# One ring of weight buffers in the second phase, and a product of two weights built in pieces in the opening

## The edit

In the opening, W_q and W_k come in four pieces each (two of the eight row blocks), with a semaphore for each pair of pieces. The first six groups of A grow side by side in six banks (the four of `pb` and the two of `pv`): for each row block, TensorE issues one matmul for each of the six. The other ten groups follow one after the other. The statistics of sub-block 0 move from ahead of A to behind group 10, on TensorE and ScalarE alike. The second x is issued when the last piece of W_q and W_k has landed.

In the second phase, the two rings become one of seven buffers (the same memory), filled in the order of use; a unit waits for the last use of the unit seven before it. The first product of an `f2` group waits for its first unit at its start and for its second unit at its fifth matmul.

```diff
--- before.py
+++ after.py
@@ -99,7 +99,8 @@
         s_lncol = sem("s_lncol")
         s_mexp = sem("s_mexp")
         s_x = [sem("s_x0"), sem("s_x1")]
-        s_w = {n: sem("s_" + n) for n in ("wq", "wk", "wv", "wg", "wo")}
+        s_w = {n: sem("s_" + n) for n in ("wv", "wg", "wo")}
+        s_wqk = [sem(f"s_wqk{c}") for c in range(4)]
         s_stg = [sem(f"s_stg{j}") for j in range(3)]
         s_wst = [sem("s_wst0"), sem("s_wst1")]
         s_xm = sem("s_xm")
@@ -190,9 +191,12 @@
                     src = bass.AP(x_t, j * SUB + 2 * c * 128 * T, [[T, 128], [128 * T, 2], [1, SUB]])
                     e.dma_start(xf[j % 2][:, 2 * c:2 * c + 2, :], src).then_inc(s_x[j % 2], 16)
 
-                for j in (0, 1):
-                    for c in range(4):
-                        load_x(j, c)
+                for c in range(4):
+                    load_x(0, c)
+
+                e.wait_ge(s_wqk[3], 32)
+                for c in range(4):
+                    load_x(1, c)
 
                 def load_unit(k):
 
@@ -226,8 +230,10 @@
                 e.wait_ge(s_xm, 16 * nsub)
 
             def gpsimd1(e):
-                e.dma_start(wqn, bass.AP(wq_n, 0, [[D, 128], [128 * D, DC], [1, D]])).then_inc(s_w["wq"], 16)
-                e.dma_start(wkn, bass.AP(wk_n, 0, [[D, 128], [128 * D, DC], [1, D]])).then_inc(s_w["wk"], 16)
+                for c in range(4):
+                    src = [[D, 128], [128 * D, 2], [1, D]]
+                    e.dma_start(wqn[:, 2 * c:2 * c + 2, :], bass.AP(wq_n, 2 * c * 128 * D, src)).then_inc(s_wqk[c], 16)
+                    e.dma_start(wkn[:, 2 * c:2 * c + 2, :], bass.AP(wk_n, 2 * c * 128 * D, src)).then_inc(s_wqk[c], 16)
                 for nm, dst, src in (("wv", wvs, wv_t), ("wg", wgs, wg_t), ("wo", wos, wo_t)):
                     e.dma_start(dst[:], bass.AP(src, 0, [[D, 128], [128 * D, DC], [1, D]])).then_inc(s_w[nm], 16)
                 for u in range(NUNIT):
@@ -245,22 +251,35 @@
                     e.matmul(psm[:], oneM[:], fold[0][:], start=True, stop=True).then_inc(s_stat, 1)
                     e.matmul(stsq[:], oneM[:], fold[1][:], start=True, stop=True).then_inc(s_stat, 1)
 
-                e.wait_ge(s_lnm, 1)
-                e.wait_ge(s_set, 4)
-                e.matmul(psm[:, 0:1], ones1f[:], thr[0:1, 1:2], start=True, stop=True).then_inc(s_misc, 1)
-                e.wait_ge(s_lncol, 1)
-                stats(0)
-
-                e.wait_ge(s_w["wq"], 16)
-                e.wait_ge(s_w["wk"], 16)
-                for ag in range(16):
-                    if ag >= 4:
-                        e.wait_ge(s_aev, ag - 3)
+
+
+                abank = [pb[0], pb[1], pb[2], pb[3], pv[0], pv[1]]
+
+                def a_matmul(ag, oc):
+                    dst = (abank[ag] if ag < 6 else pb[(ag - 6) % 4])
+                    return e.matmul(bass.AP(dst, 0, [[SUB, 128], [1, SUB]]), wqn[:, oc, (ag // 2) * 128:(ag // 2 + 1) * 128],
+                                    wkn[:, oc, (ag % 2) * 512:(ag % 2 + 1) * 512],
+                                    start=(oc == 0), stop=(oc == DC - 1), skip_group_check=True)
+
+                for oc in range(DC):
+                    if oc % 2 == 0:
+                        e.wait_ge(s_wqk[oc // 2], 32)
+                    if oc == 4:
+                        e.wait_ge(s_lnm, 1)
+                        e.wait_ge(s_set, 4)
+                        e.matmul(psm[:, 0:1], ones1f[:], thr[0:1, 1:2], start=True, stop=True).then_inc(s_misc, 1)
+                    for ag in range(6):
+                        mm = a_matmul(ag, oc)
+                        if oc == DC - 1:
+                            mm.then_inc(s_amm, 1)
+                for ag in range(6, 16):
+                    e.wait_ge(s_aev, ag - 5 if ag < 10 else ag - 3)
                     for oc in range(DC):
-                        mm = e.matmul(pb[ag % 4][:], wqn[:, oc, (ag // 2) * 128:(ag // 2 + 1) * 128],
-                                      wkn[:, oc, (ag % 2) * 512:(ag % 2 + 1) * 512],
-                                      start=(oc == 0), stop=(oc == DC - 1))
+                        mm = a_matmul(ag, oc)
                     mm.then_inc(s_amm, 1)
+                    if ag == 10:
+                        e.wait_ge(s_lncol, 1)
+                        stats(0)
                 e.wait_ge(s_aev, 16)
 
                 for i in range(nsub):
@@ -388,11 +407,14 @@
                 e.activation(cdiff[:], mask[:], AF.Exp, bias=0.0, scale=1.0).then_inc(s_mexp, 1)
                 e.wait_ge(s_set, 4)
                 squares(0)
-                mean_sq(0)
-                rstd(0)
                 for ag in range(16):
+                    src = (pb[0], pb[1], pb[2], pb[3], pv[0], pv[1])[ag] if ag < 6 else pb[(ag - 6) % 4]
                     e.wait_ge(s_amm, ag + 1)
-                    e.copy(wa[:, ag // 2, (ag % 2) * 512:(ag % 2 + 1) * 512], pb[ag % 4][:]).then_inc(s_aev, 1)
+                    e.copy(wa[:, ag // 2, (ag % 2) * 512:(ag % 2 + 1) * 512],
+                           bass.AP(src, 0, [[SUB, 128], [1, SUB]])).then_inc(s_aev, 1)
+                    if ag == 10:
+                        mean_sq(0)
+                        rstd(0)
                 for i in range(nsub):
                     aq = list(abs_units(i))
                     tq = list(tern_units(i))
@@ -577,10 +599,13 @@
 
         OP = {1: 0, 2: 1, 3: 2, 4: 3, 5: 4, 6: 5, 7: 6}
         NQ = FC // 2
+
+        RING = 7
+        unit_1 = lambda g: 16 * (g // 8) + g % 8
+        unit_2 = lambda q, r: 16 * (q // 4) + 8 + 2 * (q % 4) + r
         s_fx = sem("s_fx")
         s_xr = [sem("s_xr0"), sem("s_xr1")]
-        s_w1 = [sem(f"s_w1_{j}") for j in range(3)]
-        s_w2 = [sem(f"s_w2_{j}") for j in range(4)]
+        s_wu = [sem(f"s_wu{j}") for j in range(RING)]
         s_out = [sem(f"s_out{m}") for m in range(4)]
         s_f = {p: sem(f"s_fp{p}") for p in range(1, 8)}
         s_q = {p: sem(f"s_qp{p}") for p in range(1, 8)}
@@ -640,8 +665,7 @@
             t11 = sb2("t11", [128, SUB], F32)
             t12 = sb2("t12", [128, SUB], F32)
             t22 = sb2("t22", [128, SUB], F32)
-            w1r = [sb2(f"w1r{j}", [128, 7, 4, 128], FP8) for j in range(3)]
-            w2r = [sb2(f"w2r{j}", [128, 7, 4, 128], FP8) for j in range(4)]
+            wur = [sb2(f"wur{j}", [128, 7, 4, 128], FP8) for j in range(RING)]
 
             def flat(t):
                 return bass.AP(t, 0, [[7 * BL, 128], [1, 7 * BL]])
@@ -657,26 +681,21 @@
                 return xr[m % 2][:, d, t * SUB:(t + 1) * SUB]
 
             def sync2(e):
-                def load_w1(g):
-                    if g >= 3:
-                        e.wait_ge(s_f[4], g - 2)
-                    e.dma_start(flat(w1r[g % 3]), unit_out(g % NQ)).then_inc(s_w1[g % 3], 16)
-
-                def load_w2(q):
-
-                    p, m = (q // 4) % 2, q % 4
-                    for r in (0, 1):
-                        k = 2 * q + r
-                        if k >= 4:
-                            e.wait_ge(s_q[4], q - 1)
-                        e.dma_start(flat(w2r[k % 4]), unit_out(16 + 4 * m + 2 * p + r)).then_inc(s_w2[k % 4], 16)
-
-                for b in range(nblk):
-                    for p in (0, 1):
-                        for n in range(8):
-                            load_w1(b * NQ + p * 8 + n)
-                        for m in range(4):
-                            load_w2(b * 8 + p * 4 + m)
+                def free(u):
+
+                    v, r = divmod(u, 16)
+                    if r < 8:
+                        e.wait_ge(s_f[4], 8 * v + r + 1)
+                    else:
+                        e.wait_ge(s_q[4], 4 * v + (r - 8) // 2 + 1)
+
+                for u in range(2 * nblk * 16):
+                    v, r = divmod(u, 16)
+                    p = v % 2
+                    if u >= RING:
+                        free(u - RING)
+                    src = p * 8 + r if r < 8 else 16 + 4 * ((r - 8) // 2) + 2 * p + (r - 8) % 2
+                    e.dma_start(flat(wur[u % RING]), unit_out(src)).then_inc(s_wu[u % RING], 16)
 
             def gpsimd2(e):
                 def load_x(j):
@@ -728,9 +747,10 @@
 
                 def f1(P, g):
                     b, n = divmod(g, NQ)
-                    w = w1r[g % 3]
+                    u = unit_1(g)
+                    w = wur[u % RING]
                     if P == 1:
-                        e.wait_ge(s_w1[g % 3], 16 * (g // 3 + 1))
+                        e.wait_ge(s_wu[u % RING], 16 * (u // RING + 1))
                         if g >= 2:
                             e.wait_ge(s_g21, g - 1)
                     elif P == 2:
@@ -765,8 +785,8 @@
                     m, p = q % 4, (q // 4) % 2
                     if k0 == 0:
                         if P == 1:
-                            e.wait_ge(s_w2[(2 * q) % 4], 16 * (q // 2 + 1))
-                            e.wait_ge(s_w2[(2 * q + 1) % 4], 16 * (q // 2 + 1))
+                            u = unit_2(q, 0)
```

(6 more changed lines are left out.)

## What the kernel has to compute

```python
def attn(x):                      # x is layernorm(x)
    Q, K, V = x @ W_q.T, x @ W_k.T, x @ W_v.T
    S = einsum('bncd,bnkd->bnck', chunks(Q), chunks(K)) * decay_mask    # chunks of 32 tokens
    O = einsum('bnck,bnkd->bncd', S, chunks(V))
    return sigmoid(x @ W_g.T) * O @ W_o.T + x

def ffn(x):                       # x is layernorm(x)
    h = gelu(x @ ternary(W1).T + b1)          # 1024 -> 4096
    return h @ ternary(W2).T + b2             # 4096 -> 1024
# ternary(w): clip(round(w / mean|w|), -1, 1)

x = x + attn(layernorm(x))
x = x + ffn(layernorm(x))
```

## Baseline

| | |
|---|---|
| Time, median of 3 runs (lowest to highest) | 2780.08 us (2777.17 to 2781.12) |
| The profiled execution's own time; span of its slowest core | 2779.93 us; 2778.3 us |
| Spans of the eight cores | 2761.8 to 2778.3 us |
| Busy share of the span: TensorE, VectorE, ScalarE | 93%, 60%, 43% |
| From issue to landing, opening: W_q, W_k (2 MB each as written to the chip) | 26.8, 45.9 us, issued from 1.60 and 2.61 us |
| A weight unit, 448 KB, from issue to landing (both rings): lowest, median | 3.1, 4.5 us |
| First weight loads of the A groups start at | 48.99, 49.42, 49.85, 50.27 us |
| Last copy of A out of PSUM starts at | 77.88 us |
| The three first-layer units at the start of phase two; their median landing | issued from 1039.71 us; 6.6 us |

### Profiler output for the unedited kernel

One profiled execution on the slowest core, in us unless ns is written; L12 is line 12 of the kernel. 1 busy time (PEld: TensorE's weight loads), 2 busy tenths in 40 slices (PEclk: granted clock), 3 DMA queues, 4 the chain that ended last, 5 costly groups with the idle time before them and its releaser, 6 DMA issues.

```text
span 2778.3 us, 40951 instructions; the slowest of 8 cores (2761.8 to 2778.3 us)
## 1 busy us (share of the span) xinstructions
PE 2572.7 (93%) x12486; PEld 1163.1 (42%) x12486; DVE 1661.4 (60%) x2188; ACT 1206.5 (43%) x1716; POOL 74.4 (3%) x113
## 2 busy tenths in 40 slices
PE   3999999999999981999999999999999999999998
PEld 1444444444444440444344444444444444444443
DVE  3354545677777736557557657557557557557543
ACT  2455553444554422642542542542542542542541
POOL 0000000000000000000000000000000000000000
PEclk9999999999999995999999999999999999999999
DMA  9644442456655313223323423423423323323332
GB/s 177 176 150 151 140 143 83 119 162 175 164 150 138 103 37 96 81 99 110 126 88 112 135 85 108 133 81 122 134 79 122 131 80 124 124 85 126 111 100 89
DMA packets 108257, 329.95 MB, mean 119 GB/s; under 512 B 8466, under 2 KB 25106, under 8 KB 99858
## 3 DMA queue, kind: packets, MB, share of 16 engines
q1 hardware_dynamic: 80706, 235.06, 26.0%
q0 software_dynamic: 27344, 92.28, 12.1%
HBM read 272.78 MB, written 65.01 MB: 122 GB/s over the span
## 4 chain that ended last, share of the span: by engine, by line
PE 44%; DVE 8%; DMA 5%; issue 3%; ACT 1%; DVEq 0%; SPq 0%; ACTq 0%; POOL 0%; POOLq 0%
PE fa L759 15%; PE ga L788 11%; PE fc L759 8%; PE gc L788 4%; PE fb L759 4%; PE gb L788 3%; DMA w1r<-wq 2%; DVE ff L984 2%; DMA w2r<-wq 2%; DVE acc L1116 1%; DVE ff L986 1%; DVE ff L1003 1%; DVE acc L1094 1%; ACT fsq L851 1%; DMA xb<-xmid 1%
## 5 line engine op out<-in xcount | busy, mean ns | idle before, releaser
L759 PE MATMUL fa<-xop,w1r 128*128 128x512 f16 x2048 | 493.7, 381 | 26.5 <-DMA w1r<-wq 19.1
L788 PE MATMUL ga<-hop,w2r 128*128 128x512 bf16 x2048 | 474.7, 380 | 43.7 <-DMA w2r<-wq 28.0
L788 PEld LDWEIGHTS ga<-hop,w2r 128*128 128x128 fp8e4 x2048 | 199.0, 98 | 293.6 <-issue 62.9
L759 PEld LDWEIGHTS fa<-xop,w1r 128*128 128x128 fp8e4 x2048 | 194.3, 98 | 282.1 <-issue 65.3
L759 PE MATMUL fc<-xop,w1r 128*128 128x512 f16 x1024 | 264.2, 380 | 16.6 <-DVE xop L1028 15.3
L788 PE MATMUL gc<-hop,w2r 128*128 128x512 bf16 x1024 | 241.9, 379 | 11.6 <-DVE acc L1116 6.3
L308 PE MATMUL pb<-xns,wgs 128*128 128x512 bf16 x1024 | 239.3, 379 | 0.0
L275 PE MATMUL pb<-xns,wa 128*128 128x512 bf16 x1024 | 225.3, 381 | 1.9 <-DVE inv L558 1.0
L335 PE MATMUL pb<-qs,wos 128*128 128x512 bf16 x1024 | 226.4, 379 | 0.2 <-DVE qs L535 0.2
L286 PE MATMUL pb<-wvs,xns 128*128 128x512 bf16 x1024 | 223.6, 379 | 0.0
L927 ACT COPY t<-fa 128x512 f32<-128x512 f32 x128 | 72.9, 569 | 327.7 <-PE fa L759 327.7
(11 more groups left out here) (118 smaller groups left out, 3189.6 us busy)
## 6 DMA issues: line engine op xcount, KB each, us to landing
prep<-wu_t SPq DMA_DIRECT2D x64, 1024.0 KB, 5.4
w1r<-wq SPq DMA_DIRECT2D x128, 448.0 KB, 4.5
w2r<-wq SPq DMA_DIRECT2D x128, 448.0 KB, 4.5
xf<-x_t SPq DMA_DIRECT2D x64, 512.0 KB, 4.6
out_t<-acc POOLq DMA_DIRECT2D x32, 1024.0 KB, 5.7
xmid<-xmo SPq DMA_DIRECT2D x16, 1024.0 KB, 7.8
xb<-xmid POOLq DMA_DIRECT2D x8, 2048.0 KB, 17.3
xr<-xmid POOLq DMA_DIRECT2D x32, 512.0 KB, 7.8
```

The lines of the kernel that those rows point to most:

```text
L759: mm = e.matmul(bank[:], w[:, OP[P], kc, :], xop[:, OP[P], kc, :], start=(P in (1, 2, 5) and kc == 0), stop=(kc == 3), skip_group_check=True)
L788: mm = e.matmul(bank[:], w2r[(2 * q + k // 4) % 4][:, OP[P], k % 4, :], hop[:, k, OP[P], :], start=(P in (1, 2, 5) and k == 0), stop=(k == ...
```

## Expected

The prediction took TensorE to bound the kernel in both places, so that removed waits shorten the end. It summed 2780 - 12 (opening) + 3 (start of phase two) - 38 (ring) = 2733 us, 8 in 10 between 2715 and 2756.

## Timing with the edit

New time over old: 0.9867, so faster.

The changed kernel takes 2744.73 us against 2780.6 us, a ratio of 0.9867 (95% interval 0.9848 to 0.9887): 37 us less by the ratio, 36 us between the two medians. The profiled execution took 2742.25 us, its slowest core 2740.6 us.

The account below looks back on a forecast made before the run.

Parts of the forecast that it names:

- The opening was to give 12 us: Start of the kernel: weights arriving in pieces let A end at 65 to 69 instead of 77.8 us, 12 us less.
- A was to end at 65 to 69 us: Opening: after the last piece, 22.4 us of matmuls and about 1 us of copies, ending A then instead of at 77.8 us.
- The last pieces were to land at 41 to 45 us: Opening: with the second x held back, the weights' remaining 11.1 us of loading should shrink to about 7.4 us.
- The start of phase two was to cost 3 us: Start of second phase: seven units issued at once instead of three share the DMA engines with x, adding 3 us.
- The ring was to take 47.1 us of waits away and to give 9 us of it back to VectorE, 38 us net: Second phase: nearly all 28.0 us second-layer and 19.1 us first-layer unit waits vanish, part returning as VectorE waits; 38 us gained.
- That the last product to use a buffer (product 4) frees the second-layer buffers too late, and that more buffers let the units go out sooner: Second phase: units issued after product 4 are needed two to three products later; seven buffers allow issue several products sooner.
- The sum, 2733 us: Whole kernel: 2780 us less 12 for the opening, plus 3 for phase two's start, less 38 for the ring.

## Looking back

### Why the prediction was right, and what was mis-sized

The main cause of the measured 37 us is the ring in the second phase: with the second phase of the change alone (ring and split wait) the kernel takes 0.9900 of the time before, about 28 us less, and with the new opening alone 0.9968, about 9 us less. Between the two traces, TensorE's waits for weight units go from 47.1 us on the slowest core (41 to 47 on all) to none.

*The opening was to give 12 us.* It did: A is complete 11.7 us sooner on the slowest core, 11.9 in the median. By the trace, the wait for the last piece ends 2.9 us sooner than the wait for W_k did (45.7 against 48.6 us), and 8.7 us come from the 36 of 128 matmuls that no longer stand behind it (from there to the end of A 20.5 against 29.2 us). That the number came out so closely is in part luck. A was to end at 65 to 69 us, which is 9 to 13 us less, and the forecast took the near end. The last pieces were to land at 41 to 45 us and landed at 45.7 us; what that cost, the matmuls behind them gave back: 12 of them had been put at 0.43 us each and took about 0.22 us. From 17 to 45.7 us, while TensorE waited for pieces in between, its granted clock was half (1.2 GHz) for 17.0 us; from 44.6 us to the end of A it was full (2.4 GHz).

What the sum left out is that the rest of the first phase then waits for its own loads and copies: 3.8 us of it are given back on the slowest core, 2.2 us in the median. 2.2 us on the slowest core are one wait for W_o in the first sub-block: W_o lands 8 us later than before, at 114.6 in place of 106.6 us. The second x, issued at 45.6 us, now lands at 73.8 in place of 60.6 us, beside the loads of W_v and W_g that stand ahead of W_o; that this is the cause was not tested. 1.0 us are two waits for VectorE in later sub-blocks; the rest is not accounted for. Which of the three parts of the opening (pieces, six groups at once, the second x held back) brought how much was not tried.

*The start of phase two was to cost 3 us.* It cost 5.1 us on the slowest core, 5.5 us in the median. The step was that the four additional weight units share the DMA engines with the load of x that opens the phase; the 3 us were added without a working. The runs with three, four and seven units issued at once give 48.9 to 49.6, 50.6 to 50.9 and 54.4 to 54.9 us for that stretch, about 1.35 us for each unit of 448 KB. That is about 340 GB/s, inside the 208 to 401 GB/s that the trace shows while that burst runs. Until x had landed, the queue of the units had moved 1.38 MB before and 2.95 MB after, in the median of the cores, and the queue of x 2.5 MB both times. So about 1.6 of the 1.84 MB of the four additional units went ahead of the end of x, though the last units landed after it. Had the two queues moved the same, 2.5 MB each, the four units would have cost some 3 us, by an estimate from these numbers: the size was wrong because the units got more than an even share. The Trainium skill, "DMA: Bandwidth & Descriptors", section "Issuing engines are not separate DMA queues", says that transfers issued by different engines run on the same 16 DMA engines and interleave; the runs with three, four and seven units (stretches of 49, 51 and 55 us) agree: a queue of its own did not protect x from the units.

*The ring was to take 47.1 us of waits away and to give 9 us of it back to VectorE, 38 us net.* All 47.1 us went; 10.7 us came back, where TensorE now waits for a sum that VectorE does behind the folds of the next block. The stretch is 34.9 us shorter on the slowest core, but 28.2 us in the median of the cores. The term was sized on the core that waited longest: first-layer waits were 19.1 us there and 11.8 to 16.6 us on the other seven, and all waits for units together 41 to 47 us, 43.0 in the median. The give-back lies between 10.6 and 12.5 us on every core, 11.8 in the median. What the term left out altogether is the clock of TensorE: behind the returned waits of 2.11 us it ran at half clock for 3.4 us, 4 to 6 times on each core, and the loss by that goes from 5.1 to 8.5 us in the median. The three together, 43.0 - 11.8 - 3.4, give 27.8 us; 28.2 were measured. With the new opening and the rings of before 8.5 us were lost at half clock too, behind waits for weights, so how much of the 3.4 us the ring brought is open.

*That the last product to use a buffer (product 4) frees the second-layer buffers too late, and that more buffers let the units go out sooner*, was right as far as it went, but not the only way. With seven buffers the split wait can be undone without loss (2742.3 us). With four in the ring and the split wait (the second unit of a pair awaited at the fifth matmul, not at the first) the kernel takes 2739.5 us, with 2.8 to 6.5 us of waits; its second phase is 2.3 us longer than with seven (with 3.4 in place of 8.5 us lost at half clock, for a reason that is open), but starts 3.5 us sooner, in the medians. With four and both units awaited at the start, 30.0 us of waits are back in the median, nearly all on the second layer, and it takes 2749.8 us. So a pair of units that is released at one moment lands too late, mostly by 1 to 2 us, and either a longer lead or a later wait for its second half covers that. The same rule stands in the Trainium skill, "DMA: Bandwidth & Descriptors", section "Rules for kernel authors": issue a transfer early and wait on its semaphore late; here, in the two rings of before, the wait at the fifth matmul instead of the first took second-layer waits from 30.1 to 12.6 us on the slowest cores (30.1 to 8.2 us in the median), with no buffer added.

For the first-layer waits the split wait does little: in the two rings 16.0 us without it and 16.2 us with it on the slowest cores, 13.4 and 11.1 us in the median. A ring of four took them to 0.7 us, though it awaited both second-layer units at the start. By the programs that is one buffer more for the first layer; whether four buffers in a ring of their own would do the same was not tried.

The sum, 2733 us, was 12 us below the measured time. On the slowest cores 3.8 us of that are the rest of the first phase, 3.1 us the ring (38 said, 34.9 measured), 2.1 us the start of phase two and 0.3 us the opening; 2.5 us lie between the profiled execution (2742.25 us) and the median (2744.73 us). That VectorE's folds are what comes back, and that the half clock follows from those waits, is read from the traces; it was not tested by taking the folds away.

### What to carry to other kernels

Size a wait on all cores before you promise its removal, and ask which engine stands right behind it: here a quarter of what went came back as waits for VectorE, which the old waits had given time to catch up. Look at the granted clock behind a wait too: each stretch at half clock added 1.7 us to a wait of 2.11 us. Where a pair of loads is released at one moment and the first half is used first, wait for the second half where it is used; four buffers with that wait served as well as seven. A deeper prefetch ring also has a first fill: look at what else is loading at that moment, and at what that load holds up.

### What was not expected of the hardware

In the opening after the change TensorE works in bursts, 12 matmuls for each pair of pieces with pauses of 7.05 and 6.28 us between them. The stretches of that time (us from the start, busy us of TensorE, of its weight loads, VectorE, ScalarE and GpSimd, granted clock, DMA share, GB/s):

```profile
17.00:34.00 17.00, 9.29 (x24) 3.12 (x24) 0.00 (x0) 0.00 (x0) 0.00 (x0) 0.71 1.05 207
34.00:45.00 11.00, 4.72 (x14) 1.98 (x14) 3.02 (x5) 3.09 (x3) 0.00 (x0) 0.67 1.08 172
45.00:67.00 22.00, 20.99 (x97) 9.19 (x95) 14.41 (x9) 11.34 (x20) 0.00 (x0) 1.00 1.05 199
```

The mean granted clock is 0.71 and 0.67 while it works in bursts, a mix of the two levels of 1.2 and 2.4 GHz, and most of those matmuls start 0.43 us apart, twice the 0.216 us that they take from 46 us on at a granted clock of 1.00. It cost nothing here, because the pieces set the pace until 45.7 us.

The weights' queue, which changes float32 to bfloat16 on the way, took 61.2% of the engines' time for 10.40 MB as counted on the chip side, and the queue of x and the weight units 36.5% for 12.48 MB. A megabyte written by the first costs twice as much of the DMA engines' time.
